# Memory scores of a decoder layer: context values and remainders stationary, x1 split and moving, scores transposed back

### Which function is being tuned?

```python
scores = jnp.einsum('bsd,bmd->bsm', hidden_states, memory_tokens) * scale   # [8, 512, 64]
scores = jnp.where(memory_mask[:, None, :], scores, neg_inf)
attn = jax.nn.softmax(scores, axis=-1)
readout = jnp.einsum('bsm,bmd->bsd', attn, memory_tokens)
...
x = _layernorm(x + readout)
y1 = x @ w_up + b_up + x @ w_up_lora_a @ w_up_lora_b
y2 = relu(y1) @ w_down + b_down + ...
x = _layernorm(x + y2)
```

### Which lines change?

The scores were 16 float32 matmuls of 64 moving columns a row (for each of 4 chunks of tokens, 4 pieces of features), with x1 transposed as the stationary operand. Now the context's rounded values and its remainders, 64 columns each, make one stationary tile of 128 columns, and the transposed x1, split into a rounded value and a remainder, moves over it: 8 matmuls of 512 columns. The result holds scores as [memory x tokens], is copied to SBUF by ScalarE, transposed back by 4 TensorE transposes into the other PSUM tile, and VectorE adds the two halves before the scaling. ScalarE now rounds x1 and the context, VectorE subtracts for the remainders (before: one copy per piece of x1). The transposes of the scores stand at piece 8 and those of the probabilities at piece 9 ahead of `up`; the exponentials move from piece 7 to 8 on ScalarE. The scratch that the compiler keeps for dynamic DMA is set to 1024.

```diff
-        x1_T = sb("x1_T", [P, NK, S])
+        x1_h, x1_l = sb("x1_h", [P, NK, S], F32R), sb("x1_l", [P, NK, S], F32R)
+        ctx_hl = sb("ctx_hl", [P, NK, 2, M], F32R)
             def scores(b):
-                pe.wait_ge(t1_read, NK * (b + 1))
-                pe.wait_ge(ctx_inn, 64 * (b + 1))
+                pe.wait_ge(t1_hi, NK * b + 3)
+                pe.wait_ge(t1_lo, NK * b + 3)
+                pe.wait_ge(ctxt_hi, b + 1)
+                pe.wait_ge(ctxt_lo, b + 1)
+                for k in range(NK):
+                    if k == NK - 1:
+                        pe.wait_ge(t1_hi, NK * (b + 1))
+                        pe.wait_ge(t1_lo, NK * (b + 1))
+                    both = ctx_hl[:, k, :, :].rearrange("p n m -> p (n m)")
+                    nc.tensor.matmul(pxa[0][:, :], both, x1_h[:, k, :], start=(k == 0), stop=False)
+                    last = nc.tensor.matmul(pxa[0][:, :], both, x1_l[:, k, :], start=False, stop=(k == NK - 1))
+                last.then_inc(sct_done, 1)
+
+            def transpose_scores(b):
+                pe.wait_ge(sct_read, b + 1)
                 for c in range(NC):
-                    for k in range(NK):
-                        last = nc.tensor.matmul(pxa[0][:, c * M:(c + 1) * M], x1_T[:, k, c * P:(c + 1) * P],
-                                                ctx_T[:, k, :], start=(k == 0), stop=(k == NK - 1))
+                    last = nc.tensor.transpose(pxa[1][:, c * P:(c + 1) * P], sm2[:, c, :, :].rearrange("p n m -> p (n m)"), ident_s[:, :])
                 last.then_inc(sc_done, 1)
...
-                    if f == 8:
-                        transpose_probs(b + 1)
                     if 9 <= f < 13:
                         read_memory(b + 1, f - 9)
                 for f in range(HEAD, NF):
+                    if xattn and f == 8:
+                        transpose_scores(b + 1)
+                    if xattn and f == 9:
+                        transpose_probs(b + 1)
                     if ffn:
                         up(b, f)
...
(ScalarE)
+                    if 5 <= f < 7:
+                        for k in (2 * (f - 5), 2 * (f - 5) + 1):
+                            act.wait_ge(t1_done, NK * r + k + 1)
+                            nc.scalar.activation(x1_h[:, k, :], pxa[k % 2][:, :], ACT.Copy).then_inc(t1_hi, 1)
+                    if f == 6:
                         act.wait_ge(ctx_inn, 64 * (r + 1))
+                        nc.scalar.activation(ctx_hl[:, :, 0, :], ctx_T[:, :, :], ACT.Copy).then_inc(ctxt_hi, 1)
                         nc.scalar.activation(ctx_h[:, :], ctx_s[:, :], ACT.Copy).then_inc(ctxh_done, 1)
...
                     if f == 7:
+                        act.wait_ge(sct_done, r + 1)
+                        nc.scalar.activation(sm2[:, :, :, :].rearrange("p c n m -> p (c n m)"), pxa[0][:, :],
+                                             ACT.Copy).then_inc(sct_read, 1)
+                    if f == 8:
                         act.wait_ge(shift_done, r + 1)
                         nc.scalar.activation(sm2[:, :, :, :], sm[:, :, :].unsqueeze(2).to_broadcast([P, NC, 2, M]),
                                              ACT.Exp).then_inc(exp_done, 1)
...
(VectorE)
+                dve.wait_ge(ctxt_hi, b + 1)
+                sub(ctx_hl[:, :, 1, :], ctx_T[:, :, :], ctx_hl[:, :, 0, :]).then_inc(ctxt_lo, 1)
...
-                ps = pxa[0][:, 0:NC * M].rearrange("p (c m) -> p c m", c=NC)
-                link(nc.vector.scalar_tensor_tensor(sm[:, :, :], ps, float(np.float32(1.0) / np.sqrt(np.float32(D))), kp,
+                ps = pxa[1][:, :].rearrange("p (c n m) -> p c n m", c=NC, n=2)
+                link(nc.vector.tensor_copy(sm[:, :, :], ps[:, :, 0, :]))
+                link(nc.vector.tensor_tensor(sm[:, :, :], ps[:, :, 1, :], sm[:, :, :], ALU.add))
+                link(nc.vector.scalar_tensor_tensor(sm[:, :, :], sm[:, :, :], float(np.float32(1.0) / np.sqrt(np.float32(D))), kp,
...
-                            dve.wait_ge(t1_done, NK * r + k + 1)
-                            nc.vector.tensor_copy(x1_T[:, k, :], pxa[k % 2][:, :]).then_inc(t1_read, 1)
+                            dve.wait_ge(t1_hi, NK * r + k + 1)
+                            sub(x1_l[:, k, :], pxa[k % 2][:, :], x1_h[:, k, :]).then_inc(t1_lo, 1)
...
-    nc = _bacc.Bacc("TRN2", target_bir_lowering=False, num_devices=1)
+    nc = _bacc.Bacc("TRN2", target_bir_lowering=False, num_devices=1, dynamic_dma_scratch_size=1024)
```

More of the change, by code:

```diff
@@ L927, in ffn_rows @@
         init = sem("init2")
[L928 to L931, removed]
+        t1_done, sct_done, sc_done, ta_done, rd_done, t2_done, up_done, dn_done = map(
+            sem, ("t1_done", "xsct_done", "xsc_done", "ta_done", "rd_done", "t2_done", "up_done", "dn_done"))
+        t1_hi, t1_lo, ctxt_hi, ctxt_lo, sct_read, ctxh_done, ta_hi, exp_done, t2_hi, hid_done = map(
+            sem, ("t1_hi", "t1_lo", "ctxt_hi", "ctxt_lo", "sct_read", "ctxh_done", "ta_hi", "exp_done", "t2_hi", "hid_done"))
         ctxl_done, mask_done, shift_done, prob_done, ta_lo, rd_read, lnve_done, x2_done, t2_lo, hidl_done = map(
@@ L1013, in transpose_x1 @@
                 if k >= 2:
-                    pe.wait_ge(t1_read, NK * b + k - 1)
+                    pe.wait_ge(t1_hi, NK * b + k - 1)
+                    pe.wait_ge(t1_lo, NK * b + k - 1)
                 for c in range(NC):
@@ L1145, in beside @@
                         return
-                    if f == 5:
+                    if 5 <= f < 7:
[3 more added lines that the diff above has]
+                    if f == 6:
                         act.wait_ge(ctx_inn, 64 * (r + 1))
+                        nc.scalar.activation(ctx_hl[:, :, 0, :], ctx_T[:, :, :], ACT.Copy).then_inc(ctxt_hi, 1)
                         nc.scalar.activation(ctx_h[:, :], ctx_s[:, :], ACT.Copy).then_inc(ctxh_done, 1)
@@ L1179, in _ @@
             nc.vector.memset(half2[:, :], -0.5).then_inc(init, 1)
-            LINKS_X, LINKS_F = 6, 2
+            LINKS_X, LINKS_F = 8, 2
             def masks(b, link):
```

### What does the profiler show before the change?

How to read it: one execution, slowest core, us unless ns; L and a number is a source line. 1 busy time by engine, 2 the same in 40 slices (tenths; PEclk the granted TensorE clock), 3 DMA queues, 4 the chain that set the end, 5 groups by cost and what they waited for, 6 DMA issues and landing times.

```text
span 1494.8 us, 19704 instructions
## 1 busy us (share of the span) xinstructions
PE 1425.0 (95%) x7360; PEld 1168.8 (78%) x7360; DVE 822.0 (55%) x1510; ACT 395.4 (26%) x676; POOL 237.0 (16%) x196
## 2 busy tenths in 40 slices
PE   6999999999999998665999999999999999999997
PEld 5888888888888887453888888888888888888885
DVE  4778787878787877959225234243253343423412
ACT  4323232322222223213212222222222222222221
POOL 5130302020202022436102001001020010010100
PEclk9999999999999999665999999999999999999998
DMA  6000201010101012647001001001010010020000
GB/s 238 28 1 8 77 13 71 19 65 25 59 28 56 28 51 85 183 105 187 28 1 39 28 0 67 0 0 67 0 42 25 0 67 0 1 66 0 28 1 28
DMA packets 40637, 67.95 MB, mean 45 GB/s; under 512 B 9184, under 2 KB 9312, under 8 KB 40448
## 3 DMA queue, kind: packets, MB, share of 16 engines
q1 hardware_dynamic: 40608, 67.56, 14.3%
HBM read 51.82 MB, written 15.73 MB: 45 GB/s over the span
## 4 chain that ended last, share of the span: by engine, by line
issue 50%; POOL 3%; DVE 2%; PE 1%; DMA 0%; ACT 0%; SPq 0%; POOLq 0%; DVEq 0%; ACTq 0%
POOL x2b L1336 2%; DVE w_new L232 1%; POOL ln_rs L1322 0%; PE pxa L1024 0%; DMA mask_s<-in_mask 0%; PE pxa L1054 0%; DVE x_tok L1262 0%; DVE x_tok L1247 0%; DVE bn6b L1252 0%; POOL wd_l L247 0%; DVE w_new L236 0%; PE pup L1003 0%; ACT wd_h L241 0%; PE pup L1005 0%; SPq L180 0%
## 5 line engine op out<-in xcount | busy, mean ns | idle before, releaser
L1177 DVE TENSOR_TENSOR hid_l<-hid,hid_h 128x512 fp32r<-128x512 f32 x128 | 95.0, 742 | 452.4 <-ACT hid_h L1137 452.1
L1136 ACT ACTIVATE hid<-pup,bup_s 128x512 f32<-128x512 f32 x128 | 88.1, 688 | 529.5 <-PE pup L1005 529.5
L1003 PE MATMUL pdn<-wd_h,hid_h 128*128 128x512 f32 x512 | 206.2, 403 | 0.0
L1003 PE MATMUL pup<-x_h,w_h 128*128 128x512 f32 x512 | 202.7, 396 | 0.0
L1004 PE MATMUL pup<-x_h,w_l 128*128 128x512 f32 x512 | 202.3, 395 | 0.0
L1004 PE MATMUL pdn<-wd_h,hid_l 128*128 128x512 f32 x512 | 202.3, 395 | 0.0
L1005 PE MATMUL pdn<-wd_l,hid_h 128*128 128x512 f32 x512 | 202.2, 395 | 0.0
L1005 PE MATMUL pup<-x_l,w_h 128*128 128x512 f32 x512 | 202.1, 395 | 0.0
L387 PE MATMUL acc<-w_h,x_h 128*128 128x512 f32 x256 | 104.1, 407 | 13.7 <-POOL x_l L849 10.4
L740 DVE RECIPROCAL sc_T<-sc_T 128x512 f32<-128x512 f32 x32 | 107.1, 3347 | 16.1 <-ACT sc_T L627 16.1
L1003 PEld LDWEIGHTS pup<-x_h,w_h 128*128 128x128 f32 x512 | 96.6, 189 | 22.6
(11 more groups left out here) (156 smaller groups left out, 2462.8 us busy)
## 6 DMA issues: line engine op xcount, KB each, us to landing
x_tok<-in_x SPq DMA_DIRECT2D x8, 1024.0 KB, 5.2
out<-z_out SPq DMA_DIRECT2D x30, 256.0 KB, 2.1
x_raw<-in_xT SPq DMA_DIRECT2D x7, 1024.0 KB, 7.1
x_scratch<-x_tok SPq DMA_DIRECT2D x7, 1024.0 KB, 4.4
x_tok<-x_scratch SPq DMA_DIRECT2D x7, 1024.0 KB, 5.5
x_raw<-in_qup SPq DMA_DIRECT2D x16, 256.0 KB, 4.7
qk_tok<-in_sup SPq DMA_DIRECT2D x32, 128.0 KB, 4.7
x2b<-in_qdn SPq DMA_DIRECT2D x16, 256.0 KB, 4.3
```

Of the source, the lines that this page charges most:

```text
L1003: nc.tensor.matmul(dst, lh, rh, start=first, stop=False)
L1136: nc.scalar.activation(hid[:, f % 2, :], pup[f % 2][:, :], ACT.Relu, bias=bup_s[:, f:f + 1])
L1177: return nc.vector.tensor_tensor(dst, a, hi.bitcast(F32), ALU.subtract)
```

### How long did it take before?

| | |
|---|---|
| median time | 1499.06 us |
| profiled execution: its time, its span | 1496.57 us, 1494.8 us |
| TensorE matmuls (PE) busy | 1425.0 us, 95% |
| weight loads (PEld) busy | 1168.8 us |
| VectorE (DVE) busy | 822.0 us |
| ScalarE (ACT) busy | 395.4 us |
| GpSimd (POOL) busy | 237.0 us |
| mean granted clock of TensorE | 0.967 of full |

### What was predicted before the run?

The prediction took TensorE to bound the seven loop turns and VectorE's chain to bound the head. Its sum was 1499.06 - 8.8 + 5 = about 1495.5 us, range 1490.5 to 1499.5.

### What happened to the run time?

The edit hardly moved the run time (-0.21%).

The changed kernel takes 1494.96 us (median of 15 runs, 1493.98 to 1499.7) against 1498.91 us for the kernel before (15 runs, 1496.61 to 1501.87). The ratio is 0.9979, 95% interval 0.9971 to 0.9987. The median fell by 3.95 us, or 0.21%, where 3.6 us had been forecast. One execution of either kernel can lie several us from its median.

What follows compares the result with a forecast made beforehand.

Steps and rivals of the forecast that it cites:

- Eight split matmuls instead of 16 float32 ones save 1.25 us a turn: In seven loop turns, TensorE's scores take 1.86 us plus 0.36 for transposes, instead of 3.48; together 8.8 us saved.
- The new waits stay hidden in the loop: In the loop, exponentials end about 0.7 us before the probability transposes; ScalarE's copy has 2.8 us to land.
- The way in which the kernel would have become slower: In each loop turn, probability transposes catch up with exponentials, stalling TensorE 1.5 us: 1506 us; slower by over 0.2%: 0.07.
- The head loses about 5 us: In the head, score transposes stand behind three LoRA products and exponentials behind ScalarE's rounding: 5 us longer, all on the path.

### Why was the prediction right?

The main cause of the measured gain: in the loop, where TensorE issues without a gap, the scores' matmuls and the transposes back hold it 1.32 us less per turn (98.67 to 97.35 us), seven turns 9.3 us. Of that the head, the stage ahead of the loop that does the attention of the first row, gives 5.5 us back (43.66 to 49.14 us), because the moved steps queue there. The forecast had 8.8 and 5 us, and about 1495.5 us in sum (its own terms give 1495.3); 1494.96 us was measured.

- **Eight split matmuls instead of 16 float32 ones save 1.25 us a turn.** Right. The scores took 1.84 us instead of 3.48 us of TensorE, and the transposes 0.35 us. With the float32 matmuls alone put back, a turn took 1.75 us more and the kernel 1509.26 us, slower than the kernel before (1499.25 us): without the cheaper matmuls the rest of the change is a loss.
- **The new waits stay hidden in the loop.** Right. TensorE has no listed wait after 715 us, and from 745 to 1330 us of the loop it is busy for 585.00 of 585.00 us at the full clock, before and after. The closest is the exponentials, which end 0.8 us before the probability transposes need them (0.7 us had been forecast). The way in which the kernel would have become slower, a stall there in each turn, didn't come about.
- **The head loses about 5 us, because the score transposes stand behind the LoRA products and the exponentials behind three pieces' rounding.** Right in reason, and 0.5 us short in size. Counted from the head's start, the first dequantisation came 3.64 us later, and the row sum, which waits for the exponentials, 4.94 us later. The last 0.54 us had no term: the probability transposes wait for the late exponentials too. With the score transposes alone moved ahead, the head took 46.35 us; with the exponentials alone, 47.62 us; with all three steps in their old order, 44.21 us, and the kernel 1489.76 us. So 4.93 of the 5.48 us were order. The other 0.55 us are what is left of 3.9 us of added steps after the 3.3 us that the cheaper matmuls save in the head too. The forecast had no term for that saving, and in the order of the change it hardly shows: with the float32 matmuls put back, the head took only 0.8 us more, since the next step waits for GpSimd.
- **What the sum left out.** The stretch from the head's end to the first scores of the loop grew by 0.66 us. It starts at the lower of TensorE's two granted clocks, and in the changed kernel the full clock came later: starts of split matmuls fall from 0.43 to 0.23 us apart 6.0 us after the first x2 transpose before, 7.2 us after it with the change. The kernel with the old order in its head has 6.0 us there again and 45.81 us for the stretch (45.72 before), and the one with the exponentials alone moved has 8.5 us and 46.93 us. So an extra stay at the lower clock costs about half its length here. This varies between kernels (6.0 to 8.5 us over six traces), and one trace of each can't say whether it would vary as much between executions of one kernel. Another 0.55 us ahead of the head are in untouched code.
- **How near the sum came is in part luck.** The loop gave 0.5 us more than forecast and the head took 0.5 us more, so the two errors cancel. By the two traces, loop and head make 3.8 us of gain, and the two stretches with no term take 1.2 us of it, so that the spans differ by 2.6 us. The medians differ by 3.95 us, 15 executions of the kernel before lie between 1496.61 and 1501.87 us, and the interval of the ratio stands for a gain of 1.9 to 4.3 us. Half a microsecond is less than these runs can tell.

### What carries over to other kernels?

Where an engine issues without a gap, price a change by the distance between starts on that engine: 8 wide split matmuls and 4 transposes beat 16 narrow float32 matmuls by 1.3 us a turn, although the change added 23.2 us of work on ScalarE and 9.6 us on VectorE. Then look for the same step in the stages that aren't bound by that engine: a step moved to a later place in an in-order program queues behind whatever else stands there, and here a head that runs once gave back more than half of seven turns' gain. Place the step in each stage by what that stage waits for; the old places of the three steps, in the head alone, were worth 4.9 us. A saving in such a stage may hardly show as long as the next step waits for something else: matmuls that were 3.3 us faster in the head shortened it by only 0.8 us in the order of the change.

### What did the runs show of the hardware that had not been expected?

**A VectorE operation stretched beside GpSimd.** With the score transposes moved ahead of the LoRA products, the scaling by the mask (two SBUF inputs) took 1.12 us instead of 0.43 us. It started at 672.88 and ended at 674.00, and GpSimd's subtraction, begun at 669.20, ended at 673.72. The copy from PSUM and the addition of PSUM and SBUF just before it kept their 0.42 us beside the same GpSimd operation. In the kernel with all three steps in their old places in the head, the same scaling took 0.67 us and ended 0.28 us behind GpSimd's end. For this operation the change itself brought it in: the scaling read PSUM before, and took 0.42 us at 669.41 although GpSimd's operation ran to 669.80; now it reads SBUF. In the changed kernel's own order it runs after GpSimd's end, at 0.43 us. The trace of the kernel before already had another case: the dequantisation's operation with two SBUF inputs took 1.42 us at 673.77, beside a GpSimd subtraction begun at 673.36, and 0.68 us at 671.12, with GpSimd idle.

The Trainium skill, "SBUF — State Buffer", section "Who interferes with whom", states that a VectorE instruction with two SBUF inputs contends with a GpSimd instruction that reads SBUF, and one with at most one such input outside the two-port modes does not. These traces agree, with 1.12 and 0.67 us beside 0.43 us for the scaling, and 0.42 us for the operations that read PSUM.

**The clock rose when TensorE had just stopped.** Windows of the changed kernel in its head (stretch, length, busy time of PE, PEld, DVE, ACT, POOL, then the granted clock), then of the kernel before in the same place, then of the kernel with all three steps in their old places in the head:

```profile
663.70:667.50 3.80, 3.75 (x8) 2.48 (x8) 0.68 (x1) 2.28 (x2) 2.66 (x2) 0.50 1.07 283
667.50:668.50 1.00, 0.00 (x1) 0.00 (x0) 0.00 (x0) 0.60 (x1) 1.00 (x1) 0.71 1.09 311
668.50:671.50 3.00, 0.73 (x3) 0.63 (x4) 0.00 (x0) 0.00 (x0) 2.12 (x1) 1.00 0.13 27
671.50:674.00 2.50, 1.56 (x6) 0.97 (x4) 1.26 (x3) 0.00 (x0) 0.00 (x0) 0.50 0.00 0
```

```profile
662.40:669.40 7.00, 6.97 (x32) 6.78 (x32) 1.01 (x3) 2.74 (x3) 5.38 (x2) 0.50 0.95 235
```

```profile
663.20:667.00 3.80, 3.73 (x8) 2.48 (x8) 0.69 (x1) 2.30 (x2) 2.63 (x2) 0.50 1.07 271
667.00:671.00 4.00, 1.82 (x7) 1.34 (x7) 2.00 (x5) 0.60 (x1) 3.17 (x1) 0.50 0.42 111
```

In the changed kernel the eight split matmuls ran without a gap from 663.75 to 667.5 at the half clock (0.50, 1.2 GHz). The full clock (1.00, 2.4 GHz) was granted after that, to 671.5, while TensorE stood still for the most part; then it was back at half for the transposes. The float32 scores before kept TensorE busy for 7 us on end, 6.97 of 7.00, and the clock stayed at half throughout. The form of the matmuls alone isn't the reason either. The clock rose behind the same eight matmuls when the score transposes alone, or the exponentials alone, had been moved (1.00 from 670.6 to 674.0, and from 668.6 to 670.8). But with all three steps in their old places the same eight matmuls, 3.73 us of busy time, were followed by 0.50 up to 671. So neither busy time nor form tells the granted clock here, and what does stays open. For the head it is worth little: four transposes took 0.66 us at the full clock and 1.11 us at the half.
